# A 64-row accumulating product, widened to 128 rows with zeros, in a graph layer on one core

**Profiler page.** The page is one execution under the profiler, slowest core; times in us unless marked ns, Lnnn a source line. Parts: engine busy times, 40 slices in busy tenths (PEclk is TensorE's granted clock), DMA queues, the critical chain, the costliest instruction groups (busy, mean ns, idle before and its releaser), DMA issues.

```text
span 285.4 us, 4952 instructions
## 1 busy us (share of the span) xinstructions
PE 274.8 (96%) x1378; PEld 238.7 (84%) x1378; DVE 207.1 (73%) x694; ACT 142.6 (50%) x297; POOL 0.2 (0%) x4
## 2 busy tenths in 40 slices
PE   7899999999999999999999999999999999999980
PEld 5768898888889888988988898898889889888960
DVE  2869777877777786877778777777868777787774
ACT  3443555546445554644555464455546445554542
POOL 0000000000000000000000000000000000000000
PEclk9999999999999999999999999999999999999996
DMA  6934030615425061432606143250624326030306
GB/s 197 358 100 149 1 110 1 194 66 149 110 84 173 0 189 68 147 110 83 174 0 195 62 147 110 88 169 0 180 77 147 110 86 172 0 110 3 110 1 224
DMA packets 27030, 31.81 MB, mean 111 GB/s; under 512 B 1030, under 2 KB 26891, under 8 KB 27019
## 3 DMA queue, kind: packets, MB, share of 16 engines
q1 hardware_dynamic: 27018, 31.67, 35.8%
HBM read 19.09 MB, written 12.58 MB: 111 GB/s over the span
## 4 chain that ended last, share of the span: by engine, by line
PE 93%; DVE 2%; DMA 2%; SPq 1%; issue 1%; ACT 0%; ACTq 0%
PE bank L374 74%; PE bank L418 8%; PE bank L387 5%; PE bank L389 4%; DMA w_self<-WselfT 2%; PE bank L411 1%; DVE stats L793 0%; SPq L297 0%; PE bank L453 0%; PE bank L455 0%; ACT y_out L533 0%; DVE t_sum L785 0%; PE bank L454 0%; ACT self_hi L521 0%; DVE odd_scratch L763 0%
## 5 line engine op out<-in xcount | busy, mean ns | idle before, releaser
L515 ACT CAST x_hi<-x_in 128x384 fp32r<-128x384 f32 x64 | 32.8, 512 | 108.2 <-PE bank L418 106.5
L785 DVE SCALAR_TENSOR_TENSOR t_sum<-bank,inv_deg,s_sb 128x384 f32<-128x384 f32 x64 | 39.5, 617 | 52.2 <-PE bank L389 49.9
L374 PE MATMUL bank<-nb_hi,x_hi 128*128 128x384 f32 x192 | 51.0, 373 | 0.0
L533 ACT ACTIVATE y_out<-t_sum,shift,rstd 128x384 f32<-128x384 f32 x63 | 44.4, 710 | 5.3 <-DVE shift L827 3.4
L374 PE MATMUL bank<-self_hi,x_hi 128*128 128x384 f32 x192 | 44.5, 338 | 1.1 <-ACT self_hi L521 1.1
L374 PE MATMUL bank<-self_lo,x_hi 128*128 128x384 f32 x192 | 44.1, 337 | 0.0
L374 PE MATMUL bank<-nb_lo,x_hi 128*128 128x384 f32 x192 | 43.9, 337 | 0.0
L374 PE MATMUL bank<-self_hi,x_lo 128*128 128x384 f32 x192 | 43.7, 336 | 0.0
L374 PE MATMUL bank<-nb_hi,x_lo 128*128 128x384 f32 x192 | 43.7, 336 | 0.0
L691 DVE TENSOR_TENSOR x_lo<-x_in,x_hi 128x384 fp32r<-128x384 f32 x64 | 35.5, 555 | 9.9 <-ACT x_hi L515 9.5
L374 PEld LDWEIGHTS bank<-nb_hi,x_hi 128*128 128x128 f32 x192 | 30.7, 188 | 12.1 <-issue 11.7
(11 more groups left out here) (62 smaller groups left out, 193.5 us busy)
## 6 DMA issues: line engine op xcount, KB each, us to landing
x_in<-x_t SPq DMA_DIRECT2D x15, 768.0 KB, 4.5
out<-y_out SPq DMA_DIRECT2D x15, 768.0 KB, 3.9
adj_in<-adj SPq DMA_DIRECT2D x16, 256.0 KB, 4.3
out<-y_out SPq DMA_DIRECT2D x4, 192.0 KB, 2.7
w_self<-WselfT SPq DMA_DIRECT2D x3, 192.0 KB, 3.7
w_adj<-WadjT SPq DMA_DIRECT2D x3, 192.0 KB, 4.0
w_rev<-WrevT SPq DMA_DIRECT2D x3, 192.0 KB, 4.8
rel<-rel_weights SPq DMA_DIRECT2D x1, 424.0 KB
```

Of the source, the lines that this page charges most:

```text
L374: last = nc.tensor.matmul(bank[:, 0:H], lhs[slot][:, c * N:(c + 1) * N], rhs[:, c, :], start=(n == 0 and c == 0), stop=(closed and n == le ...
L515: nc.scalar.copy(x_hi[of.slot][:, :], x_in[of.gslot][:, of.j, :]).then_inc(x_hi_done, 1)
L533: nc.scalar.activation(y_out[done.gslot][:, done.j, :], t_sum[done.gslot][:, done.j, :], ACT.Identity, bias=shift[done.gslot][:, done.j:do ...
L785: nc.vector.scalar_tensor_tensor(out=t_sum[of.gslot][:, of.j, :], in0=ps_c[of.slot][:, 0:H], scalar=inv_deg[of.gslot][:, of.j:of.j + 1], i ...
```

**Timings so far.**

| of the profiled execution | value |
|---|---|
| its own span | 285.4 us |
| TensorE matmul busy | 274.8 us, 96% |
| TensorE weight load busy | 238.7 us, 84% |
| VectorE busy | 207.1 us, 73% |
| ScalarE busy | 142.6 us, 50% |
| mean granted TensorE clock | 0.991 |
| chain that ended last | TensorE 93% |
| the product with 64 rows (L418), 64 times | mean 433 ns |
| product of 384 columns with z_lo (L389), 64 times | mean 335 ns |
| idle of the load queue before the load of L418 | 15.7 us in all |
| idle of the load queue before the load of L387 | 0.4 us in all |
| VectorE making `factors`, 64x512 (L750), 16 times | median 789 ns |
| VectorE making z_lo, 128x384 (L697), 64 times | mean 552 ns |
| VectorE busy from 100 to 120 us | 15.37 us |

**Task.**

```python
def _L0_gnn_ref(hs, heads, rels, E, Wadj, badj, Wrev, brev, Wself, bself, Wr, br, Wrr, brr):
    adj = heads.astype(hs.dtype); radj = jnp.swapaxes(adj, 1, 2)
    deg = adj.sum(-1); rdeg = radj.sum(-1)
    deg_c = jnp.where(deg > 0, deg, 1.0); rdeg_c = jnp.where(rdeg > 0, rdeg, 1.0)
    ctx = jnp.matmul(adj, hs @ Wadj.T + badj) / deg_c[..., None]
    ctx = ctx + jnp.matmul(radj, hs @ Wrev.T + brev) / rdeg_c[..., None]
    ctx = ctx + hs @ Wself.T + bself
    agg = jnp.einsum('bij,bijr->bir', adj, E[rels])
    rel = agg @ Wr.T + br * deg[..., None]
    rr = jnp.swapaxes(rels, 1, 2) + NUM_BASE
    rr = jnp.where(rr > NUM_BASE, rr, 0)
    ragg = jnp.einsum('bij,bijr->bir', radj, E[rr])
    rel = rel + ragg @ Wrr.T + brr * rdeg[..., None]
    return ctx + rel
x = _layernorm(x + _L0_gnn_ref(x, adj, adj, ...), axis=-1)
```

**Modification.**

`factors` and `bias_rhs` get 128 rows in place of 64. VectorE writes zeros to rows 64 to 127 of `bias_rhs` once, ahead of the two instructions that fill rows 0 to 63, and the instruction that makes `factors` for a group now writes all 128 rows, where the table's limits give zeros in the upper 64. The bias product of each graph so multiplies 128 rows. Its result is the same.

```diff
--- before.py
+++ after.py
@@ -105,7 +105,7 @@
         e_sel = sb("e_sel", [R, 2, KB])
         biases = sb("biases", [5, H])
         bias_all = sb("bias_all", [KB, H], fp32r)
-        bias_rhs = sb("bias_rhs", [KB, H], fp32r)
+        bias_rhs = sb("bias_rhs", [P, H], fp32r)
 
 
         x_in = [sb(f"x_in{s}", [P, G, HC * N]) for s in range(2)]
@@ -113,7 +113,7 @@
         a_r = [sb(f"a_r{s}", [P, G, N], fp32r) for s in range(2)]
         t_sum = [sb(f"t_sum{s}", [P, G, H]) for s in range(2)]
         y_out = [sb(f"y_out{s}", [P, G, H]) for s in range(2)]
-        factors = [sb(f"factors{s}", [KB, G, N], fp32r) for s in range(2)]
+        factors = [sb(f"factors{s}", [P, G, N], fp32r) for s in range(2)]
         deg = [sb(f"deg{s}", [P, G]) for s in range(2)]
         inv_deg = [sb(f"inv_deg{s}", [P, G]) for s in range(2)]
         stats = [sb(f"stats{s}", [P, G, 6]) for s in range(2)]
@@ -438,7 +438,7 @@
                 products(ps_z[at.slot], at.slot, nb_hi, nb_lo, before, True).then_inc(z_done, 1)
                 if at.is_graph(2):
 
-                    wait(pe, bias_ready, 2)
+                    wait(pe, bias_ready, 3)
                     bias_product(at + -2)
                     bias_product(at + -1)
                 if at.is_graph(1):
@@ -732,6 +732,7 @@
             def bias_side():
 
                 dve.wait_ge(bias_hi_done, 1)
+                nc.vector.memset(bias_rhs[KB:P, :].bitcast(fp32), 0.0).then_inc(bias_ready, 1)
                 nc.vector.tensor_copy(bias_rhs[0:LOW, :], bias_all[0:LOW, :].bitcast(fp32)).then_inc(bias_ready, 1)
                 nc.vector.tensor_tensor(bias_rhs[LOW:KB, :], ps_c[1][LOW:KB, 0:H], bias_all[LOW:KB, :].bitcast(fp32),
                                         ALU.subtract).then_inc(bias_ready, 1)
@@ -747,8 +748,8 @@
                 s = of.gslot
                 wait(dve, deg_row_done, of.group())
                 wait(dve, s_done, of.graphs(-1 - G - of.j))
-                nc.vector.tensor_scalar(factors[s][:, :, :], ps_deg[0:KB, :].rearrange("p (j n) -> p j n", j=G),
-                                        tab[0:KB, C_LIM:C_LIM + 1], tab[0:KB, C_LIM + 1:C_LIM + 2],
+                nc.vector.tensor_scalar(factors[s][:, :, :], ps_deg[:, :].rearrange("p (j n) -> p j n", j=G),
+                                        tab[:, C_LIM:C_LIM + 1], tab[:, C_LIM + 1:C_LIM + 2],
                                         ALU.max, ALU.min).then_inc(factors_done, 1)
                 wait(dve, deg_done, of.group())
                 nc.vector.tensor_scalar(deg[s][:, :], deg[s][:, :], 1.0, None, ALU.max).then_inc(deg_max_done, 1)
```

**After the run.** Change in run time: -8.2%.

The kernel with 128 rows takes 263.73 us (263.59 to 264.1, 4 runs), against 287.47 us for the kernel before beside it. The ratio is 0.9182, with a 95% interval of 0.9169 to 0.9195: 23.7 us, or 8.2%, are gone. The span of the profiled execution went from 285.4 to 261.8 us at the same granted clock of 0.991.

The account below looks back on a forecast made before the run. TensorE was taken to set the pace. From 287.4 us, 24.8 us of gaps were subtracted and 0.3 us for the memset added, giving 262.9 us; a little saved at the start made it 262.7 us, range 261.5 to 265.5.

Parts of the forecast that it names:

- TensorE bounds the kernel where the change acts: Whole kernel: TensorE sets the pace, 96% busy with 93% of the chain of waits; VectorE, at 73%, waits 49.9 us.
- The gap is one of tile size, not of place: Around each 64-row bias product: row count causes the lost time, 0.40 us a graph, not its position in the order.
- A load of another tile size is not run ahead: Weight loads into and after the 64-row product: a changed tile size keeps them from starting under the running product.
- A saving of 0.40 us in each of 62 graphs, 24.8 us: Bias product's surroundings: gaps of 0.09, 0.20 and 0.11 us vanish in each of 62 graphs, 24.8 us in all.
- The memset adds 0.3 us at the start: Before the first bias product, which waits for the zero-writing line: about 0.3 us more.
- little: First two bias products: a small extra saving, taking the forecast from 262.9 to 262.7 us.
- The factor op doesn't grow with its rows: VectorE's op making factors: 128 rows should take 0.55 us, like 32 rows of 384.
- VectorE lags more but does not hold TensorE: VectorE in each graph: 3.17 us of work in about 3.76 us; heavy steps lag more, within the slack.
- about 2 us of slack: VectorE's results in each graph: about 2 us to spare, to absorb the greater lag of its heavy steps.

**Why the prediction held, and where its sum was off.**

The main cause: the one 64-row product among 20 products of 128 rows broke TensorE's cadence twice a graph. TensorE set the pace, so the 0.39 us lost in each graph stood in the time in full: from the third bias product to the last the profiled kernel became 23.82 us shorter, and the measured time fell by 23.7 us. With the product alone put back to 64 rows, the rest of the change kept, the time is 287.58 us, as before; with 96 rows it is 264.30 us, nearly as with 128.

The forecast was 262.7 us, range 261.5 to 265.5, and 263.73 us was measured. Point by point:

- **TensorE bounds the kernel where the change acts.** Right. After the change VectorE still waits 34.3 us for it in all, and with the bias product left out altogether the time fell by another 11.5 us.
- **The gap is one of tile size, not of place.** Right. It was read from the contrast with the neighbour product (the product of z with the adjacency), which also switches operands but is 128x128 and showed 0.4 us of idle load queue in all 64 graphs. The prediction left unused what this 0.4 us is: it lies in the only two places where the neighbour product itself follows a product of 64 rows, 0.25 us at the start (before its load at 20.23 us) and 0.18 us at the end. The end in the timeline of the kernel before:

```profile
276.12 0.18 PEld L418 LDWEIGHTS bank<-bias_rhs,factors 64*128 64x128 f32 x1 [0.25 <-issue]
276.13 0.43 PE L418 MATMUL bank<-bias_rhs,factors 64*128 64x384 f32 x1
...
276.49 0.19 PEld L387 LDWEIGHTS bank<-z_hi,a_r 128*128 128x128 f32 x1 [0.18 <-issue]
```

  So the gap goes with the product of 64 rows, whichever product comes behind it; after the change both are gone (0.0 us). The order of TensorE's instructions is the same after the change too. Two 64-row products in a row cost only 10.6 us more than one (64 times 0.165 us), so the loss is paid at the switch, going in and coming out, and a 64-row load behind a 64-row product is hidden. "A load of another tile size is not run ahead" was right as a statement; its loose form, that the row count matters, is too wide, since 96 rows cost only 0.007 us a graph more than 128. The Trainium skill, "TensorEngine Tiling (Array Packing)", section Tiling Modes, Key Properties, says that changing the tiling mode drains the TensorE; its list of modes has 128, 64 and 32 rows. By that rule, a 64-row product pays on both sides and a pair of them pays no more than one, and the runs agree: 0.25 us of idle load queue ahead of the load going in, 0.18 to 0.25 us ahead of the load coming out, 0.39 us net a graph. The traces show the late loads, not the drain itself.
- **A saving of 0.40 us in each of 62 graphs, 24.8 us.** This is the term that was mis-sized, by 1.0 us, and it makes up nearly all of the distance from 262.7 to 263.73. The stretch from the third bias product to the last, 61 steps, became 23.82 us shorter, 0.39 us a step. The 0.40 was a sum of differences of rows rounded to 0.01 us, read in one graph. And there are 61 such steps, not 62: the last product saved nothing on its way out, since after it VectorE sets the end. From VectorE's last low part of z (z_lo) to its last sum (t_sum) there are 2.02 us before and 2.03 us after, though TensorE's product with z_lo starts 1.41 us after z_lo's start before and 1.02 us after it now.
- **The memset adds 0.3 us at the start.** Right in kind. It takes 0.38 us on VectorE ahead of the two instructions that fill the bias rows, and the first bias product starts at 19.88 us instead of 19.69. The "little" that the first two products were to save came to nothing: the first own product after them starts at 20.98 us instead of 20.79, still 0.19 us late. The program makes it wait for ScalarE's copy of the first graph's bank, and that copy starts 0.19 us later too (20.35 instead of 20.16). The third bias product starts 0.09 us later, the rest being its own gap going in, which is gone. So the start added 0.09 us where the sum had 0.3 less 0.2. That the memset is worth the 0.19 us is not shown, as the start differs by more between executions: with the same memset and 96 rows the first bias product started at 19.57 us, and without the memset, in the kernel with the 64-row product doubled, at 20.19. With the bias product put back to 64 rows and the rest of the change kept, the whole wider VectorE work cost 0.2% (0.1 to 0.3%).
- **The factor op doesn't grow with its rows.** Right: 789 ns with 64 rows, 794 ns with 128.
- **VectorE lags more but does not hold TensorE.** Right. It is busy 187.71 of 229.77 us in the steady stretch, 82%. From the end of z_lo to the start of the load that wants it there were 2.05 to 2.44 us in the steady graphs before, and 1.53 to 2.05 us are left. The forecast had about 2 us of slack.

The chain of VectorE at the very end, from the last low part of z to its last sum, in the timeline of the kernel before and of the kernel after:

```profile
275.42 0.55 DVE L697 TENSOR_TENSOR z_lo<-bank,z_hi 128x384 fp32r<-128x384 f32 x1
...
277.32 0.16 DVE L827 SCALAR_TENSOR_TENSOR shift<-moments,rstd 128x2 f32<-128x2 f32 x1
277.44 0.62 DVE L785 SCALAR_TENSOR_TENSOR t_sum<-bank,inv_deg,s_sb 128x384 f32<-128x384 f32 x1
```

```profile
251.78 0.56 DVE L697 TENSOR_TENSOR z_lo<-bank,z_hi 128x384 fp32r<-128x384 f32 x1
...
252.80 0.34 PE L389 MATMUL bank<-z_lo,a_r 128*128 128x384 f32 x1
...
253.69 0.16 DVE L828 SCALAR_TENSOR_TENSOR shift<-moments,rstd 128x2 f32<-128x2 f32 x1
253.81 0.62 DVE L786 SCALAR_TENSOR_TENSOR t_sum<-bank,inv_deg,s_sb 128x384 f32<-128x384 f32 x1
```

In both the sum follows right behind `shift`, VectorE's own work, and not behind TensorE's product.

**What to carry to other kernels.**

In a stream of products that TensorE paces, look at the idle time of the load queue that the profile puts down to "issue", and at the shapes on either side of it. If a product with another tile size sits alone among full ones, pad its rows with zeros to the size of its neighbours, or put the small ones next to each other: the padding here cost a memset and 0.2%, and the switch cost 0.39 us each time. The busy share of TensorE doesn't show this loss; the distance between starts does.

**What the runs showed of the hardware.**

- A 64x128 load takes 183 ns and a 128x128 load 188 ns, and the products of 384 columns have the same pace, 0.17 us; yet the 64-row product alone among full ones cost 0.55 us of the kernel's time per graph, the 128-row one 0.18. The Trainium skill, "TensorE: Matmul & The Clock Gate", section LDWEIGHTS (loading the stationary operand), says that a load's time goes by its columns and not by its rows; the traces agree for the load by itself, and show that it isn't the whole price of fewer rows.
- 96 rows run at nearly the pace of 128 (264.30 us against 263.73), so full rows aren't needed to avoid the switch. Row counts between 64 and 96 were not run.
- The weight load behind a change between 64 and 128 rows, either way, starts only with its own product, after 0.18 to 0.25 us of idle load queue. A 64-row load behind a 64-row product starts 0.17 us ahead of its product, and with each 64-row product doubled the kernel took only 0.165 us more for each. Why the load is held back at the change, no run here shows.
